# Eight PSUM banks divided anew, and the orders of five engines with them

## What was changed

`N_GP` falls from 4 to 2 and `N_PAIR` rises from 2 to 3. All five orders are written anew, lags included; the steps themselves and their shapes stay, and where a step was cut in parts the parts stay the same. The banks and the waits follow from the orders by the functions above.

```diff
@@ -88,35 +88,35 @@
 
 
 PE_ORDER = """
-    mx.SA.2/2 et.ff/2 pv.CA.1/3 f1.A.1/2 mb.SA.0/2 mx.SA.0/2 f1.A.0/2 o.CA.0/3 mt.SA/2 o.CA.1/3 st.SA.0/2 f2.A/2
-    yt.ff/3 st.SA.1/2 v.XA/1 f1.B.0/3 mx.XA.0/1 mem/2 f1.B.1/3 mx.XA.1/1 k.CA/2 pv.SA.0/2 st.SA.2/2 f1.B.3/3
-    f1.B.2/3 mt.XA/1 pv.SA.1/2 st.XA.0/1 et.ENC/1 o.SA.0/2 o.SA.1/2 st.XA.1/1 pv.XA.0/1 k.ENC/1 q.ENC/1 yt.CA/2
-    pv.XA.1/1 mb.ENC.0/1 mx.ENC.0/1 o.XA.0/1 q.CA/2 o.XA.1/1 mt.ENC/1 v.ENC/1 st.ENC.0/1 f2.B.1/3 mb.CA.1/2
-    mx.CA.1/2 f2.B.0/3 mb.CA.0/2 mx.CA.0/2 yt.SA/1 pv.ENC.0/1 v.CA/2 mt.CA/2 k.SA/1 st.CA.1/2 o.ENC/1 q.SA/1
-    st.CA.0/2 q.XA/0 k.XA/0 mb.SA.1/1 mx.SA.1/1 pv.CA.0/2 v.SA/1 mb.SA.2/1
+    v.CA/3 mb.CA.1/3 mx.CA.1/3 mt.ENC/2 k.XA/1 v.XA/1 mb.CA.0/3 mx.CA.0/3 q.XA/1 st.ENC.0/2 mt.CA/3 v.ENC/2
+    yt.SA/2 st.CA.1/3 k.SA/2 pv.ENC.0/2 st.CA.0/3 q.SA/2 o.ENC/2 mb.SA.0/2 pv.CA.1/3 mx.SA.0/2 v.SA/2 mb.SA.1/2
+    mx.SA.1/2 et.ff/2 pv.CA.0/3 f1.A.0/2 f1.A.1/2 mb.SA.2/2 mx.SA.2/2 o.CA.0/3 o.CA.1/3 f2.A/2 mx.XA.0/1 mt.SA/2
+    yt.ff/3 mem/2 st.SA.1/2 f1.B.3/3 f1.B.2/3 f1.B.0/3 k.CA/2 mx.XA.1/1 f1.B.1/3 st.SA.0/2 et.ENC/1 f2.B.0/3
+    pv.SA.0/2 st.SA.2/2 mt.XA/1 f2.B.1/3 k.ENC/1 pv.SA.1/2 st.XA.0/1 o.SA.0/2 o.SA.1/2 st.XA.1/1 pv.XA.0/1
+    q.ENC/1 pv.XA.1/1 mb.ENC.0/1 mx.ENC.0/1 yt.CA/2 o.XA.0/1 o.XA.1/1 q.CA/2
 """
 ACT_ORDER = """
-    et.ff/2 f1.A.1/2 mt.SA/2 f1.A.0/2 yt.ff/3 st.SA.0.0/2 v.XA/1 st.SA.1.0/2 st.SA.0.1/2 f1.B.0/3 mem/2
-    st.SA.1.1/2 k.CA/2 f1.B.1/3 st.SA.2.1/2 st.SA.2.0/2 mt.XA/1 f1.B.2/3 f1.B.3/3 st.XA.0.0/1 st.XA.0.1/1
-    et.ENC/1 st.XA.1.0/1 st.XA.1.1/1 k.ENC/1 q.ENC/1 qr.ENC/1 yt.CA/2 q.CA/2 qr.CA/2 mt.ENC/1 v.ENC/1
-    st.ENC.0.1/1 st.ENC.0.0/1 yt.SA/1 v.CA/2 mt.CA/2 k.SA/1 q.SA/1 qr.SA/1 st.CA.1.0/2 st.CA.0.1/2 st.CA.0.0/2
-    st.CA.1.1/2 q.XA/0 k.XA/0 qr.XA/0 v.SA/1
+    q.CA/3 qr.CA/3 v.CA/3 mt.ENC/2 k.XA/1 v.XA/1 q.XA/1 mt.CA/3 v.ENC/2 yt.SA/2 st.ENC.0.0/2 st.ENC.0.1/2 k.SA/2
+    st.CA.1.0/3 st.CA.1.1/3 q.SA/2 qr.XA/1 qr.SA/2 st.CA.0.0/3 st.CA.0.1/3 v.SA/2 et.ff/2 f1.A.0/2 f1.A.1/2
+    mt.SA/2 yt.ff/3 mem/2 f1.B.3/3 f1.B.2/3 f1.B.0/3 k.CA/2 st.SA.1.1/2 f1.B.1/3 st.SA.1.0/2 et.ENC/1
+    st.SA.0.0/2 st.SA.0.1/2 mt.XA/1 st.SA.2.0/2 st.SA.2.1/2 k.ENC/1 st.XA.0.0/1 st.XA.0.1/1 st.XA.1.1/1
+    st.XA.1.0/1 q.ENC/1 qr.ENC/1 yt.CA/2
 """
 DVE_ORDER = """
-    mx.SA.2.0/2 mx.SA.2.1/2 pv.CA.1/3 mx.SA.0.1/2 mx.SA.0.0/2 o.CA/3 ln.D3/3 st.SA.0.0/2 nx.D3/3 st.SA.0.1/2
-    f2.A/2 kr.XA/1 st.SA.1.0/2 st.SA.1.1/2 mx.XA.0.0/1 mx.XA.0.1/1 mx.XA.1.0/1 mx.XA.1.1/1 ln.E1/1 st.SA.2.1/2
-    st.SA.2.0/2 kr.CA/2 pv.SA.0/2 nx.E1/1 pv.SA.1/2 o.SA/2 ln.D2/2 nx.D2/2 pv.XA.0/1 kr.ENC/1 pv.XA.1/1
-    mx.ENC.0.0/1 mx.ENC.0.1/1 o.XA/1 ln.L0/1 st.ENC.0.1/1 nx.L0/1 st.ENC.0.0/1 f2.B.1/3 ln.D1/1 mx.CA.1.0/2
-    mx.CA.1.1/2 nx.D1/1 f2.B.0/3 mx.CA.0.0/2 mx.CA.0.1/2 pv.ENC.0/1 st.CA.1.0/2 st.CA.1.1/2 o.ENC/1 kr.SA/1
-    ln.E2/1 st.CA.0.1/2 st.CA.0.0/2 nx.E2/1 mx.SA.1.0/1 mx.SA.1.1/1 pv.CA.0/2
+    o.XA/2 ln.L0/2 mx.ENC.0.1/2 nx.L0/2 mx.CA.1.0/3 mx.CA.1.1/3 ln.D1/2 mx.CA.0.0/3 mx.CA.0.1/3 nx.D1/2
+    st.ENC.0.0/2 st.ENC.0.1/2 st.CA.1.0/3 st.CA.1.1/3 pv.ENC.0/2 st.CA.0.0/3 kr.SA/2 st.CA.0.1/3 o.ENC/2 ln.E2/2
+    mx.SA.0.0/2 nx.E2/2 pv.CA.1/3 mx.SA.1.0/2 pv.CA.0/3 mx.SA.0.1/2 mx.SA.1.1/2 mx.SA.2.0/2 kr.XA/1 o.CA/3
+    ln.D3/3 mx.SA.2.1/2 nx.D3/3 f2.A/2 mx.XA.0.0/1 st.SA.1.0/2 ln.E1/1 nx.E1/1 st.SA.1.1/2 mx.XA.0.1/1
+    mx.XA.1.0/1 mx.XA.1.1/1 st.SA.0.0/2 st.SA.0.1/2 f2.B.0/3 pv.SA.0/2 st.SA.2.0/2 st.SA.2.1/2 f2.B.1/3 kr.CA/2
+    pv.SA.1/2 kr.ENC/1 o.SA/2 ln.D2/2 pv.XA.0/1 nx.D2/2 pv.XA.1/1 mx.ENC.0.0/1
 """
 POOL_ORDER = """
-    ln.D3/3 add.dec_ff2/3 ln.E1/1 add.sa_bo/2 add.xa_bo/1 ln.D2/2 ln.L0/1 add.enc_bo/1 affine/1 ln.D1/1 ln.E2/1
-    add.enc_ff2/1 add.ca_bo/2
+    ln.L0/2 affine/2 ln.D1/2 ln.E2/2 add.enc_ff2/2 ln.D3/3 ln.E1/1 add.dec_ff2/3 add.sa_bo/2 add.enc_bo/1
+    add.xa_bo/1 ln.D2/2 add.ca_bo/2
 """
 SP_ORDER = """
-    ldC/1 w.k.SA/1 ldX/1 w.o.ENC/1 w.q.SA/1 w.q.XA/0 w.v.SA/1 w.k.XA/0 w.o.CA/2 store/3 ldXT/0 ldCT/0 w.v.XA/0
-    w.k.CA/1 w.o.SA/1 w.k.ENC/0 w.q.ENC/0 w.o.XA/0 w.q.CA/1 w.v.ENC/0 w.v.CA/1
+    ldXT/1 ldCT/1 w.o.ENC/2 w.v.SA/2 w.o.CA/3 w.k.CA/2 w.k.ENC/1 w.o.SA/2 w.q.ENC/1 w.o.XA/1 w.q.CA/2 w.v.CA/2
+    w.k.XA/0 ldC/1 ldX/1 w.v.XA/0 store/3 w.q.XA/0 w.v.ENC/1 w.k.SA/1 w.q.SA/1
 """
 
 
@@ -140,7 +140,7 @@
 SP, SP_LAG = parse(SP_ORDER)
 MAX_LAG = max(lag for lags in (PE_LAG, ACT_LAG, DVE_LAG, POOL_LAG, SP_LAG) for lag in lags.values())
 
-N_GP, N_PAIR, N_SLOT, N_RING = 4, 2, 4, 8
+N_GP, N_PAIR, N_SLOT, N_RING = 2, 3, 4, 8
```

## The computation

```python
x = LN(x + MHA(q=x, kv=ctx, no bias)) * gamma + beta        # XA, then L0
# encoder on the context
c = ctx + MHA(LN_E1(ctx), LN_E1(ctx), bias=rel_enc)          # ENC
memory = c + relu(LN_E2(c) @ ff1.T + b) @ ff2.T + b          # f1.A, f2.A
# decoder on x
y = x + MHA(LN_D1(x), LN_D1(x), bias=rel_self + causal)      # SA
y = y + MHA(LN_D2(y), memory, bias=rel_cross)                # CA
out = y + relu(LN_D3(y) @ ff1.T + b) @ ff2.T + b             # f1.B, f2.B
```

## Where the time went without the edit

| | before |
|---|---|
| median of the runs | 4726.55 us |
| profiled execution | 4725.71 us |
| its span | 4723.8 us |
| busy: TensorE | 4569.0 us (97%) |
| busy: VectorE | 3744.4 us (79%) |
| busy: ScalarE | 2539.6 us (54%) |
| busy: GpSimd | 915.9 us (19%) |
| moved by DMA | 349.60 MB |

### Profiler output for the unedited kernel

One profiled execution on the slowest core, in us unless ns is written; L12 is line 12 of the kernel. 1 busy time (PEld: TensorE's weight loads), 2 busy tenths in 40 slices (PEclk: granted clock), 3 DMA queues, 4 the chain that ended last, 5 costly groups with the idle time before them and its releaser, 6 DMA issues.

```text
span 4723.8 us, 134850 instructions
## 1 busy us (share of the span) xinstructions
PE 4569.0 (97%) x51280; PEld 3333.3 (71%) x51280; DVE 3744.4 (79%) x6266; ACT 2539.6 (54%) x5057; POOL 915.9 (19%) x1287
## 2 busy tenths in 40 slices
PE   4899999999999999999999999999999999999997
PEld 3677777777777777777777777777777777777775
DVE  4788888788888888888887888888888888888884
ACT  2455555555555555555555555555555555555553
POOL 0111211212122121112112121121211121121120
PEclk8999999999999999999999999999999999999998
DMA  5222222222222222222222222222222222222220
GB/s 182 70 70 77 67 75 79 68 73 79 68 73 76 68 74 75 68 79 68 73 79 68 73 81 68 71 79 65 75 77 66 78 72 69 79 68 75 79 64 19
DMA packets 240079, 349.60 MB, mean 74 GB/s; under 512 B 44800, under 2 KB 108064, under 8 KB 239648
## 3 DMA queue, kind: packets, MB, share of 16 engines
q1 hardware_dynamic: 238880, 342.62, 25.6%
q10 hardware_dynamic: 1152, 6.32, 0.3%
HBM read 331.97 MB, written 16.89 MB: 74 GB/s over the span
## 4 chain that ended last, share of the span: by engine, by line
PE 86%; DVE 7%; issue 5%; SPq 1%; DMA 0%; POOL 0%; DVEq 0%; ACT 0%; ACTq 0%; POOLq 0%
PE GP L615 23%; PE GP L607 15%; PE GP L723 10%; PE GP L748 9%; PE SC L678 9%; PE GP L736 7%; PE SC L652 4%; PE SC L672 4%; PE SC L641 3%; PE GP L600 3%; DVE NM_xa L940 2%; DVE PR L951 1%; DVE OB L969 1%; DVE OB L974 1%; PE GP L711 1%
## 5 line engine op out<-in xcount | busy, mean ns | idle before, releaser
L793 ACT ACTIVATE PR<-PR 128x1024 f32<-128x1024 f32 (+2 forms) x768 | 792.2, 1048 | 318.0 <-DVE PR L958 184.8
L615 PE MATMUL GP<-ff_sb,HID 128*128 128x256 f32 (+1 forms) x3072 | 714.3, 386 | 1.7 <-ACT HID L832 1.7
L615 PEld LDWEIGHTS GP<-ff_sb,HID 128*128 128x128 f32 (+1 forms) x3072 | 561.5, 188 | 105.4 <-issue 12.5
L940 DVE TENSOR_REDUCE NM_sa<-SC 128x4 bf16<-128x1024 f32 (+1 forms) x384 | 449.7, 1211 | 56.7 <-PE SC L652 53.7
L748 PE MATMUL GP<-YTF,ff_sb 128*128 128x256 f32 x2048 | 482.0, 384 | 1.1 <-ACT YTF L776 1.1
L832 ACT ACTIVATE HID<-GP,col_sb 128x256 f32<-128x256 f32 (+1 forms) x1024 | 351.2, 424 | 148.6 <-PE GP L748 148.6
L748 PEld LDWEIGHTS GP<-YTF,ff_sb 128*128 128x128 f32 x2048 | 380.0, 191 | 69.9 <-ACT HID L832 20.6
L951 DVE TENSOR_TENSOR PR<-SC,tk_ca 120x1024 f32<-120x1024 f32 x256 | 301.6, 1220 | 116.4 <-PE SC L678 113.6
L951 DVE TENSOR_TENSOR PR<-SC,tk_sa 128x1024 f32<-128x1024 f32 x256 | 301.6, 1220 | 112.0 <-PE SC L678 112.0
L940 DVE TENSOR_REDUCE NM_xa<-SC 128x8 bf16<-128x960 f32 x256 | 284.5, 1153 | 78.0 <-PE SC L652 78.0
L969 DVE STREAM_TRANSPOSE OB<-GP 128x512 f32<-128x512 f32 x448 | 316.7, 707 | 16.8 <-PE GP L723 16.7
(11 more groups left out here) (184 smaller groups left out, 9143.0 us busy)
## 6 DMA issues: line engine op xcount, KB each, us to landing
w_ring<-in_wm SPq DMA_DIRECT2D x1024, 256.0 KB, 2.7
XT<-in_x_t SPq DMA_DIRECT2D x64, 256.0 KB, 2.9
X<-in_x SPq DMA_DIRECT2D x64, 256.0 KB, 2.7
out<-YF SPq DMA_DIRECT2D x64, 256.0 KB, 2.2
CT<-in_ctxt_t SPq DMA_DIRECT2D x64, 120.0 KB, 2.5
C<-in_ctxt SPq DMA_DIRECT2D x64, 120.0 KB, 2.1
ff_sb<-in_wff ACTq DMA_DIRECT2D x2, 2048.0 KB, 13.1
tk_sa<-lines SPq DMA_DIRECT2D x1, 2048.0 KB, 10.5
```

The lines of the kernel that those rows point to most:

```text
L615: i = mm(b_[0:nt, D * t:D * (t + 1)], src[:, k, nt * t:nt * (t + 1)], w[:, k, :], start=k == 0, stop=k == n_k - 1)
L793: nc.scalar.activation(dst, src, ACT.Exp).then_inc(p_ready["sem"][ACT_LAG[s]], 1)
L940: nc.vector.tensor_reduce(dst[:, :, 2 * cs[0]:2 * cs[0] + w], pair(s)[0:nt, :, 0:w * n].rearrange("p j (m n) -> p j m n", n=n), AX.X, ALU. ...
```

## Expected

The prediction took TensorE to bound the kernel, so that only its idle time could move. Its terms summed as 4726 - 20 - 10 - 7 + 7 = about 4696 us, with a range of 4645 to 4745 us.

## Timing with the edit

Slower: a run takes 2.7% more time than it did.

The changed kernel took 4849.66 us (median of four runs, 4848.29 to 4854.65), the kernel before 4724.3 us beside it: a ratio of 1.0268, 95% interval 1.0255 to 1.0280. It is 125 us slower, outside the range of the prediction and on the other side.

A forecast was written before the change was run, and what follows sets the result against it.

The forecast's parts named there:

- TensorE bounds the kernel and only its idle time can move: From 400 to 4400 us TensorE is busy 3951.98 of 4000 us; only 48 us idle and the modelled ends can move.
- The third pair takes 20 us off the wait behind the XA maxima: Weight loads wait 36.0 us in 56 times behind the XA maxima; cut to plain gaps, about 20 us come back.
- 10 us come back at the output projection of SA: Waits of 24.0 us for YT_sa, 0.49 us each, fall to plain gaps because the new order puts other work ahead.
- Filling and draining cost 5 to 10 us less: At the pipeline's ends: an item takes about 2.65 passes instead of 2.87; half the shortening showing saves 5 to 10 us.
- The change adds only 5 to 10 us of waits, for single banks: Each other result waits for its bank's reader; mostly covered, tight at the end of feed-forward and maxima: 5 to 10 us.
- The way to the other side: Two banks too few while VectorE runs late: each of 64 items waits 0.5 us more, about 4750 us; slower has 0.24.

## Review

### Why the prediction was wrong

The main cause of the outcome: with two single banks, three pairs and the new orders, TensorE, which has hardly any slack here, stands still for 2.80 us of every pass instead of 0.86 us. It does so at five places where an input, a bank or a pair comes late, and its busy time hardly changes. The pass grew from 71.80 to 73.48 us, which over the 59 store intervals that follow the fifth store is 99 of the 123 us between the profiled executions; 24 us are the drain at the end.

**TensorE bounds the kernel and only its idle time can move: right.** Its busy time went from 4569.0 to 4558.1 us, its idle time from 400 to 4400 us from 48 to 152 us.

**The third pair takes 20 us off the wait behind the XA maxima: wrong.** The weight loads no longer have a row for this wait, but that of the matmuls rose from 0.24 to 0.43 us a pass. VectorE's new order put the reduction of the second half of `mx.XA.0` behind two additions and a layer norm, so the pair came free late, third pair or not. With that reduction and one of the SA maxima moved forward, the kernel took 4830.94 us instead of 4849.66 us, and the wait was gone.

**10 us come back at the output projection of SA: right in itself, and outweighed.** From 400 to 4400 us weight loads waited 24.0 us for `YT_sa` before and 9.8 us after, but 37.4 us for `XT` at the same line, which had no row before.

**Filling and draining cost 5 to 10 us less: wrong in sign.** The prediction counted 2.65 passes from an item's first to its last TensorE step instead of 2.87. The orders themselves give 2.70 (`k.XA/1` to `f2.B.1/3`) instead of 2.82 (`q.XA/0` to `f2.B.0/3`), about half that gain. The filling did get shorter, the first output being stored 6.4 us earlier, but draining cost 24 us more, together 18 us more where 5 to 10 us less were forecast. Before, the last passes, partly empty, ran 32 us faster than full ones, after, only 9 us. A count of positions doesn't say how much a partly empty pass can shrink.

**The change adds only 5 to 10 us of waits, for single banks: this is the step that failed.** The prediction took the orders to leave time enough for two single banks but for one tight place, at the end of the feed-forward and maxima stretch. The place was right and its size too small. The transpose `yt.ff` waits there for 0.53 us a pass. Its own input was ready only 0.33 us before the bank (normalised at 2404.43 us, bank read at 2404.76 us), so no more than that is the bank's; over 64 items this is an estimate of 21 us, or 34 us with the whole wait. The larger part had no term at all. The first maxima step of the pass, `mb.CA.1`, waits 0.62 us for a pair, `k.XA` 0.61 us for the load of `CT`, and `o.XA.1` 0.29 us for `XT`, its input. With the 0.43 us of the XA maxima the five waits are 2.49 us a pass, and TensorE's idle time grew by 1.94 us a pass.

**How much room there was for the division.** With the division alone put under the old orders, the kernel took 5859 us, 1133 us above the same orders with four single banks and two pairs; with only the single banks cut from four to two, it took 5728 us. So the new orders are no free gain on top of the division: with two single banks and three pairs they take 1009 us less than the old ones. The old orders were written for the other division, so 1133 us isn't its price under orders made for it. Nor do the new orders stand by themselves: with four single banks and two pairs under them (and two reductions of VectorE moved forward) the kernel took 5378 us.

**Not seen at all: the load of `CT`.** The prediction looked at the orders of TensorE and its readers and left out SyncE's. There the load stands behind the load of `XT`, which has to wait for `o.XA.1` near the end of the pass. With that load put ahead of the wait for `XT`, the kernel took 4818.39 us, a quarter of the loss back. With the two VectorE reductions moved forward besides, it took 4783.92 us.

**The way to the other side was named, and sized too small:** 0.5 us a pass of waits for a bank or a pair, ending at 4750 us. It was 1.94 us of idle time more, and two of the five waits were for inputs, not for banks or pairs.

What stays open: 57 us are left with the load of `CT` earlier and the two reductions moved forward. In the profiled execution, 63 us above the one before, about 46 us are longer passes (72.57 instead of 71.80 us), 25 us are the last passes, and 9 us were won before the fifth store. The waits of `yt.ff` and of `o.XA.1` and the longer drain are read from the traces, and nothing was changed to test them. The wait of `mb.CA.1` isn't the ring's alone: with a free pair given to it besides the earlier load of `CT`, the time stayed at 4818.51 us, because the next step then waited for its cast. How much the division costs under the best orders for it can't be told from these runs: the new orders with the third pair and four single banks would need ten banks, and there are eight.

### What to carry to other kernels

Where one engine is 97% busy and all else is threaded around it, a smaller ring of buffers isn't costed by the bank it takes away but by every reader that is more than one place behind; try the division alone under the old orders first, and then see what the new orders win back. Read the order of the queue that issues the loads with the same care as those of the engines: a load that is free to go stands behind one that isn't. And before a wait is put down to a buffer, look at what would have ended next: removing one wait of 33 us in total won nothing, and removing another of the same size won 31 us.

### What the runs showed of the hardware

- Under the old orders with two single banks and two pairs, TensorE's work has gaps of up to 2.6 us at some ten places of a pass. Behind the longest, its granted clock was 0.66 to 0.68 in single stretches of 10 us, where 32 `pv` matmuls took 2.76 us instead of 1.50 us. The mean clock over the run was 0.951, and the same matmuls kept TensorE busy 6% longer (4845.0 against 4564.7 us). In the changed kernel the gaps, five in a pass and the longest 0.9 us, left it at 1.00.
- Under the old orders with two single banks, TensorE stood at the turn of the loop for up to 5.3 us with no releaser in the profile, in 37 of some 44 passes with three pairs and in 17 of some 46 with two. What ends it wasn't found.
